# Local attention with V as the stationary operand and the softmax divided before its transposes

**Trace summary.** One profiled execution on the slowest core, in us unless ns is written; L12 is line 12 of the kernel. 1 busy time (PEld: TensorE's weight loads), 2 busy tenths in 40 slices (PEclk: granted clock), 3 DMA queues, 4 the chain that ended last, 5 costly groups with the idle time before them and its releaser, 6 DMA issues.

```text
span 3439.1 us, 70525 instructions
## 1 busy us (share of the span) xinstructions
PE 3307.5 (96%) x21187; PEld 2823.1 (82%) x21202; DVE 2736.3 (80%) x5847; ACT 2003.2 (58%) x3330; POOL 2200.6 (64%) x2727
## 2 busy tenths in 40 slices
PE   7997999999999999999999999999999999999997
PEld 6985788888888888888888888888888888888885
DVE  4666888888788888888888888888888888887884
ACT  4442556656656656656655665665666665655652
POOL 3336766676666666666667666667666667666761
PEclk8568999999999999999999999999999999999999
DMA  4113000012000012100003100003100002000000
GB/s 148 41 42 115 15 23 18 14 59 82 30 14 28 14 34 104 33 14 27 14 32 103 36 15 23 18 14 113 42 14 23 14 2 89 23 0 0 0 0 25
DMA packets 37324, 125.00 MB, mean 36 GB/s; under 512 B 5392, under 2 KB 13200, under 8 KB 36368
## 3 DMA queue, kind: packets, MB, share of 16 engines
q10 hardware_dynamic: 13824, 56.63, 4.5%
q0 software_dynamic: 6528, 37.75, 3.2%
q1 hardware_dynamic: 16784, 28.36, 2.6%
HBM read 82.88 MB, written 39.85 MB: 36 GB/s over the span
## 4 chain that ended last, share of the span: by engine, by line
PE 74%; DVE 12%; issue 9%; ACT 2%; DVEq 1%; POOL 0%; ACTq 0%; DMA 0%; SPq 0%; POOLq 0%
PE bY L466 12%; PE bQK L348 12%; PE bV L437 10%; PE bV L395 8%; PE bPVO L404 8%; PE bSIM L376 6%; PE bV L453 4%; PE bPT L367 3%; PE bTR L481 3%; DVE arena L804 2%; DVE arena L810 2%; DVE arena L784 2%; DVE ss_raw L763 1%; PE bPVO L473 1%; PE bSIM L518 1%
## 5 line engine op out<-in xcount | busy, mean ns | idle before, releaser
L1061 POOL TENSOR_TENSOR arena<-arena,tabB 128x128 f32<-128x128 f32 x1536 | 855.7, 586 | 591.0 <-DVE arena L810 586.8
L1052 POOL TENSOR_TENSOR rq<-ss,neghalf 128x8 f32<-128x8 f32 x384 | 632.1, 1646 | 350.4 <-DVE ss L767 339.5
L348 PE MATMUL bQK<-Wqkv,xT 128*128 128x512 f32 x2304 | 636.8, 412 | 25.1 <-DVE arena L810 19.2
L466 PE MATMUL bY<-zT,W 128*128 128x256 f32 x2112 | 514.6, 385 | 5.9 <-DVE hT L868 5.9
L1068 POOL TENSOR_TENSOR arena<-arena 128x512 f32<-128x512 f32 x384 | 494.3, 1287 | 33.6 <-POOL arena L1061 7.0
L348 PEld LDWEIGHTS bQK<-Wqkv,xT 128*128 128x128 f32 x2304 | 405.4, 189 | 117.4 <-DVE arena L810 25.2
L669 ACT ACT_TABLE_LOAD x280 | 359.2, 1283 | 192.0 <-PE bY L466 188.3
L466 PEld LDWEIGHTS bY<-zT,W 128*128 128x128 f32 x2112 | 386.9, 191 | 52.7 <-issue 8.1
L611 ACT ACTIVATE arena<-bQK 128x512 f32<-128x512 f32 x384 | 229.2, 597 | 330.5 <-PE bQK L348 328.0
L404 PE MATMUL bPVO<-V,PTs 128*128 128x65 f32 x3072 | 388.3, 269 | 8.3 <-ACT PTs L628 7.9
L404 PEld LDWEIGHTS bPVO<-V,PTs 128*128 128x128 f32 x3072 | 374.9, 191 | 15.8 <-ACT PTs L628 15.8
(11 more groups left out here) (137 smaller groups left out, 5775.3 us busy)
## 6 DMA issues: line engine op xcount, KB each, us to landing
split_dram<-unit_split ACTq DMA_DIRECT2D x48, 768.0 KB, 3.3
Wqkv<-split_dram POOLq DMA_DIRECT2D x24, 1536.0 KB, 7.3
unit<-in_wqkv_dram ACTq DMA_DIRECT2D x48, 384.0 KB, 3.1
W<-in_w_dram SPq DMA_DIRECT2D x30, 256.0 KB, 2.7
Wo<-in_wo_dram SPq DMA_DIRECT2D x6, 1024.0 KB, 4.7
W<-in_w_dram SPq DMA_DIRECT2D x6, 768.0 KB, 4.3
out_dram<-y SPq DMA_DIRECT2D x4, 512.0 KB, 3.6
x<-in_x_dram SPq DMA_DIRECT2D x1, 1792.0 KB, 11.6
```

The costliest lines, as they stand in the source:

```text
L348: last = mm(bQK[:], xT[second][:, a, c, :], Wqkv[:, g * KC + c, w, 0:2 * GF], start=t == 0, stop=t == len(terms) - 1)
L466: last = mm(bY[:, a * TOK:(a + 1) * TOK], W1[:, 2 * c1 + a, c, :], zT[:, c, :], start=c == 0, stop=c == KC - 1)
L1052: T(rq[:], ss[:], neghalf[:], ALU.pow).then_inc(rq_ready, 1)
L1061: last = T(dst[:, :, lo:lo + DH // 2], src[:, :, hi:hi + DH // 2], tabB[:, a:a + 1, lo:lo + DH // 2].broadcast_to([P, HG, DH // 2]), ALU.mult)
```

**Starting point.**

| what | value |
|---|---|
| time, median of 3 runs | 3438.89 us |
| span of the profiled execution | 3439.1 us |
| TensorE matmul (PE) busy | 3307.5 us, 96% |
| TensorE weight load (PEld) busy | 2823.1 us, 82% |
| VectorE (DVE) busy | 2736.3 us, 80% |
| ScalarE (ACT) busy | 2003.2 us, 58% |
| GpSimd (POOL) busy | 2200.6 us, 64% |
| granted TensorE clock, most slices | 9 tenths or more |
| share of PE in the chain that ended last | 74% |
| product with V, L404: matmuls, mean of one | 3072, 269 ns |
| exponential, L659: 128x512, mean of one | 631 ns |
| copy of 128x256 from PSUM on ScalarE, L633 | 385 ns |
| reciprocal on VectorE, L793, 1000 to 2500 us | 174 ns |

**Task.**

```python
def attn_layer(x, Wqkv, qs, ksc, Wo):
    q, k, v = jnp.split(x @ Wqkv, 3, -1)          # 16 heads of 64
    q, k = l2norm(q) * qs, l2norm(k) * ksc        # then rotary tables on both
    ...
    sim = jnp.einsum('bhwie,bhwje->bhwij', bq, bk2) * QK_SCALE
    sim = jnp.where(mask, -jnp.finfo(sim.dtype).max, sim)
    attn = jax.nn.softmax(sim, -1)
    out = jnp.einsum('bhwij,bhwje->bhwie', attn, bv2)
    return out.transpose(0, 2, 1, 3).reshape(b, n, INNER) @ Wo

for i in range(DEPTH):                            # DEPTH = 6
    x = attn_layer(shift_tokens(x), ...) + x
    x = ffn_layer(shift_tokens(x), ...) + x
```

**Patch.** The product with V is turned round: V (128 x 64) is the stationary operand and the transposed probabilities (128 x 128) are the moving one. Even heads write the upper 64 partitions of the result and odd heads the lower 64, and the result comes out transposed. So the transposes of O on TensorE, O itself and the column of ones go. The softmax's sum now comes from the exponentials (one instruction a head, with the negated maximum as bias and an accumulated sum), so VectorE's subtraction goes too. VectorE takes the reciprocal of the sums, and GpSimd multiplies the probabilities by it ahead of their transposes. GpSimd's four multiplications with the rotary table become one, and that table is made once a layer. Some buffers are doubled or moved.

```diff
 TensorE
-                        pe.wait_ge(exp_ready, i + 1)
+                        pe.wait_ge(pn_ready, i + 1)
...
-                            last = nc.tensor.transpose(bPT[:, h * P:(h + 1) * P], pr[(k + 1) % 2][:, h, :], ident)
+                            last = nc.tensor.transpose(bPT[:, h * P:(h + 1) * P], pn[(k + 1) % 2][:, h, :], ident)
...
-                            last = mm(bPVO[:, h * 65:h * 65 + 65], PTs[(k + 1) % 2][:, (h % 2) * 2 + h // 2, :], V65[(k + 1) % 4][:, h, :],
-                                      start=True, stop=True)
+                            r0 = DH * (h % 2)
+                            last = mm(bPVO[r0:r0 + DH, (h // 2) * P:(h // 2 + 1) * P], Vs[(k + 1) % 4][:, h, :],
+                                      PTs[(k + 1) % 2][:, (h % 2) * 2 + h // 2, :], start=True, stop=True)
...
-                        pe.wait_ge(on_ready, i + 1)
-                        for j in range(2):
-                            last = nc.tensor.transpose(bPVO[:, j * P:(j + 1) * P], O[(k + 1) % 2][:, j * P:(j + 1) * P], ident)
-                        last.then_inc(ot_done, 1)
 ScalarE: the copy to OTs moves from before the copies of PTs and V to behind them
-                    i = s - 4
-                        act.wait_ge(ot_done, i + 1)
...
+                    i = s - 3
+                        act.wait_ge(pv_done, i + 1)
...
+                        fn(OTs[(k + 5) // GROUPS % 2][:, 2 * g:2 * g + 2, :].rearrange("p c t -> p (c t)"), bPVO[:, 0:GF], ACT.Copy).then_inc(ots_ready, 1)
...
-                        fn(pr[k % 2][:], sc[k % 2][:], ACT.Exp).then_inc(exp_ready, 1)
+                        for h in range(HG):
+                            last = fn(pr[k % 2][:, h, :], masked[k % 2][:, h, :], ACT.Exp, bias=nmx[k % 2][:, h:h + 1],
+                                      accum_out=psums[k % 2][:, h:h + 1])
+                        last.then_inc(exp_ready, 1)
 VectorE
-                        V.tensor_reduce(mx[:], masked[:], axis=AX_X, op=ALU.max).then_inc(mx_ready, 1)
+                        V.tensor_reduce(nmx[k % 2][:], masked[k % 2][:], axis=AX_X, op=ALU.max, negate=True).then_inc(mx_ready, 1)
...
-                        V.reciprocal(rec[:].unsqueeze(2), pv[:, :, DH:DH + 1]).then_inc(rec_ready, 1)
...
-                        V.tensor_tensor(O[(k + 1) % 2][:].rearrange("p (h d) -> p h d", h=HG), pv[:, :, 0:DH],
-                                        rec[:].unsqueeze(2).broadcast_to([P, HG, DH]), ALU.mult).then_inc(on_ready, 1)
...
-                        V.tensor_tensor(sc[k % 2][:], masked[:], mx[:].unsqueeze(2).broadcast_to([P, HG, P]),
-                                        ALU.subtract).then_inc(sub_ready, 1)
 VectorE, behind final_add and ahead of the copy to qkT
+                    i = s - 2
+                    if live(i, TS):
+                        dve.wait_ge(exp_ready, i + 1)
+                        if due(i - 1):
+                            dve.wait_ge(pn_ready, i - 1)
+                        V.reciprocal(rec[k % 2][:], psums[k % 2][:]).then_inc(rec_ready, 1)
 GpSimd: rq, then u2, then the division, then u
-                            for lo, hi in ((0, DH // 2), (DH // 2, 0)):
-                                last = T(dst[:, :, lo:lo + DH // 2], src[:, :, hi:hi + DH // 2],
-                                         tabB[:, a:a + 1, lo:lo + DH // 2].broadcast_to([P, HG, DH // 2]), ALU.mult)
-                        last.then_inc(u2_ready, 1)
+                        T(u2[:].rearrange("p (g z d) -> p g z d", z=2, d=DH // 2),
+                          qn[:].rearrange("p (g z d) -> p g z d", z=2, d=DH // 2)[:, :, ::-1, :],
+                          tabB[:].rearrange("p g (z d) -> p g z d", z=2), ALU.mult).then_inc(u2_ready, 1)
+                    i = s - 2
+                    if live(i, TS):
+                        pool.wait_ge(rec_ready, i + 1)
+                        if due(i - 1):
+                            pool.wait_ge(pt_done, i - 1)
+                        T(pn[k % 2][:], pr[k % 2][:], rec[k % 2][:].unsqueeze(2).broadcast_to([P, HG, P]), ALU.mult).then_inc(pn_ready, 1)
```

More of the change, by code:

```diff
@@ L98, in program @@
         x1 = sb("x1", [P, NB, D])
-        arena = sb("arena", [P, 8, MH * P])
+        arena = sb("arena", [P, 9, MH * P])
         def region(i, heads):
@@ L123, in program @@
         m_rstd = sb("m_rstd", [P, 1])
-        qln = [sb(f"qln{i}", [P, D]) for i in range(2)]
-        cst = [sb(f"cst{i}", [P, D]) for i in range(2)]
+        qln = [arena[:, 8, i * D:(i + 1) * D] for i in range(2)]
+        cst = [arena[:, 8, (2 + i) * D:(3 + i) * D] for i in range(2)]
         V33 = [sb(f"V33_{i}", [P, MH, MD + 1]) for i in range(2)]
@@ L166, in program @@
         tabA = sb("tabA", [P, 2, DH])
-        tabB = sb("tabB", [P, 2, DH])
+        tabB = sb("tabB", [P, 2 * HG, DH])
         qn = half(0, 1)
@@ L172, in program @@
         qkT = [half_by(3, i, 4) for i in range(2)]
-        masked = half_by(6, 0, HG)
-        mx = sb("mx", [P, HG])
-        sc = [half_by(4, i, HG) for i in range(2)]
+        masked = [half_by(6, i, HG) for i in range(2)]
+        nmx = [sb(f"nmx{i}", [P, HG]) for i in range(2)]
         pr = [half_by(5, i, HG) for i in range(2)]
+        psums = [sb(f"psums{i}", [P, HG]) for i in range(2)]
+        rec = [sb(f"rec{i}", [P, HG]) for i in range(2)]
+        pn = [half_by(4, i, HG) for i in range(2)]
         PTs = [sb(f"PTs{i}", [P, HG, P]) for i in range(2)]
[L178 to L181, removed]
+        Vs = [sb(f"Vs{i}", [P, HG, DH]) for i in range(4)]
+        OTs = [region(7, OC), region(8, OC)]
         xs = sb("xs", [P, 2, P])
@@ L210, in program @@
         out_done = sem("out_done")
-        qk_done, v_done, sim_done, pv_done, ot_done, pt_done, tr_done = [
-            sem(n) for n in ("qk_done", "v_done", "sim_done", "pv_done", "ot_done", "pt_done", "tr_done")]
+        qk_done, v_done, sim_done, pv_done, pt_done, tr_done = [
+            sem(n) for n in ("qk_done", "v_done", "sim_done", "pv_done", "pt_done", "tr_done")]
         wo_done, w1_done, w2_done, xt_done, sh_done, zt_done = [
@@ L217, in program @@
         gelu_ready, xts_ready, sh_ready, z_ready = [sem(n) for n in ("gelu_ready", "xts_ready", "sh_ready", "z_ready")]
-        ssr_ready, ss_ready, qn_ready, u1_ready, mx_ready, sub_ready, rec_ready, on_ready = [
-            sem(n) for n in ("ssr_ready", "ss_ready", "qn_ready", "u1_ready", "mx_ready", "sub_ready", "rec_ready", "on_ready")]
+        ssr_ready, ss_ready, qn_ready, u1_ready, mx_ready, rec_ready, pn_ready = [
+            sem(n) for n in ("ssr_ready", "ss_ready", "qn_ready", "u1_ready", "mx_ready", "rec_ready", "pn_ready")]
         h_ready, y1_ready, y_ready, ffo_ready, bst_ready, mv_ready, ve_ready, xn_ready = [
@@ L254, in sweep @@
         def sweep(eng, body):
-            body(0)
+            body(0, fresh=True)
             body(1)
@@ L262, in sweep @@
                 body(base + NPAIR - 1, refill=True)
-                body(base + NPAIR)
+                body(base + NPAIR, fresh=True)
                 body(base + NPAIR + 1)
@@ L268, in sweep @@
                 body(n, split=False, refill=n == (L - 1) * NPAIR - 1)
-            with eng.Fori((L - 1) * NPAIR, NT) as n:
+            body((L - 1) * NPAIR, split=False, fresh=True)
+            with eng.Fori((L - 1) * NPAIR + 1, NT) as n:
                 body(n, split=False)
@@ L334, in transpose_y, with body @@
                 last.then_inc(xt_done, 1)
-            def body(n, split=True, refill=False):
+            def body(n, split=True, refill=False, fresh=False):
                 layer = n // NPAIR
@@ L436, in body @@
                         for c in range(OC):
-                            last = mm(bV[:, 0:D], OTs[:, c, :], Wo[:, c, :], start=c == 0, stop=c == OC - 1)
+                            last = mm(bV[:, 0:D], OTs[1 if k == 3 else 0][:, c, :], Wo[:, c, :], start=c == 0, stop=c == OC - 1)
                         last.then_inc(wo_done, 1)
@@ L611, in body @@
                         fn(sq[:], bQK[:], ACT.Square).then_inc(sq_ready, 1)
-                    i = s - 4
-                    if live(i, TS):
-                        act.wait_ge(ot_done, i + 1)
[L615 to L622, removed]
                     i = s - 3
@@ L632, in body @@
                             act.wait_ge(pv_done, s - 3)
-                        fn(V65[k % 4][:, :, 0:DH], bV[:, 0:GF].rearrange("p (h d) -> p h d", h=HG), ACT.Copy).then_inc(v_ready, 1)
+                        fn(Vs[k % 4][:].rearrange("p h d -> p (h d)"), bV[:, 0:GF], ACT.Copy).then_inc(v_ready, 1)
+                    i = s - 3
+                    if live(i, TS):
+                        g = (k + 1) % GROUPS
+                        G = 2 * n + (k + 5) // GROUPS - 2
+                        act.wait_ge(pv_done, i + 1)
+                        if g == 0 and due(G - 1):
+                            act.wait_ge(wo_done, G - 1)
```

(66 more changed lines are left out.)

2 lines of the change are left out of this document (removed).

**Effect.** Run time went up by 3.6%.

The changed kernel takes 3564.27 us (median of 4 runs, 3553.61 to 3575.03) against 3439.15 us before (3437.22 to 3443.24): a ratio of 1.0355, 95% interval 1.033 to 1.038. It is slower by 125 us. The profiled execution has a span of 3573.3 us. The mean granted TensorE clock is 0.968, and was 0.969 before, so the clock is not the difference.

A forecast was written before the change was run, and what follows sets the result against it. TensorE, busy 96% of the span, was taken to bound the kernel; with the softmax's longer way, a pair changes by 1.5 + 2.0 - 1.3 = +2.2 us, 48 pairs by +105 us: 3540 us, range 3370 to 3640.

The forecast's parts named there:

- three short slots: Slots k = 0, 1, 2: 7.3 to 7.4 us from transposes to transposes against 6.86, 0.5 us longer each, +1.5 us a pair.
- two slots with the second feed-forward product: Slots k = 4, 5: reciprocal behind the final additions, division after it; each about 1.0 us longer, +2.0 us a pair.
- two slots with the output projection: Slots k = 3, 7: they have room and gain 0.65 us each, -1.3 us a pair.
- the remaining slot: Slot k = 6: comes out even, no change.
- The long way to the transposes: Softmax's way to the transposes grows and TensorE waits in order: 7.3 to 7.4 us in a short slot against 6.86.
- the four exponentials: On ScalarE, in the chain from transposes to transposes: taken as some 1.0 us for all four.
- the V product: On TensorE: about 0.85 us with its drain; 0.4 us goes from it if the column halves overlap.
- The reciprocal behind the final additions: On VectorE in slots k = 4, 5: reciprocal waits behind the final additions; each slot about 1.0 us longer.
- the second final addition: On VectorE, ahead of the reciprocal in slots k = 4, 5: taken as 0.84 us alone.
- TensorE's own gain: Less TensorE work, 0.6 to 0.7 us a slot over 384 slots; this alone would give about 3200 us.
- The rival: GpSimd, exponentials and final additions quick enough for most slots to keep half of TensorE's 0.65 us: about 3320 us; faster 0.24.

**Why the prediction was right.**

The time lay in the forecast range and on the forecast side: 3540 us (3370 to 3640) were predicted, 3564 us measured, slower with a chance of 0.70. The mechanism was right, a longer way of the softmax to its transposes that TensorE has to wait for. That the number came so near is in part luck: of the three terms of the sum for a pair of sequences, one came out larger and two much smaller than forecast, and these errors partly cancel.

| term of a pair, us | forecast | measured |
|---|---|---|
| three short slots (k = 0, 1, 2, with neither the output projection nor the second feed-forward product) | +1.5 | +2.54 |
| two slots with the second feed-forward product (k = 4, 5) | +2.0 | +0.72 |
| two slots with the output projection (k = 3, 7) | -1.3 | -0.55 |
| the remaining slot (k = 6) | 0 | +0.11 |
| a pair | +2.2 | +2.82 |

**The main cause.** The kernel became slower because TensorE, which takes its work in order, waits at the transposes of the probabilities for GpSimd's division. The profile after charges 259.0 us to this wait, in 281 waits; before, those transposes waited 0.2 us in all. With TensorE waiting for the exponentials alone, while GpSimd still divided, the kernel took 3416.88 us: 147 us less than the changed kernel and 0.9913 of the kernel before. The loss was 125 us, so this wait is more than all of it.

**The long way to the transposes** was the prediction's main term, and held. It was summed as 7.3 to 7.4 us from transposes to transposes in a short slot against 6.86 us, and measured at 7.56 to 7.65 us. The three short slots of a pair lose 2.54 us together, where 1.5 were forecast; in part because the 6.86 us were the longest of the three slots before (6.66, 6.86, 6.74). The term that was most mis-sized is the four exponentials: about 1.0 us was taken, but in one short slot of the trace after they need 1.65 us, from 1713.29 to 1714.94. They begin 0.39 us apart, which is more than a quarter of the 0.63 us that the one exponential of four heads took before, and the last read of a sum ends 0.09 us behind the last exponential. With one exponential and one sum for the four heads the kernel took 3492.48 us, 72 us less; the exponential then takes 0.72 us. Other terms were taken too long: the division 1.29 us for 1.04, and the V product with its drain 0.85 us for the 0.71 us from its first weight load to the copy. The table load of 1.28 us stood in this chain as forecast, and with the copy of the V product moved from ahead of it to behind the exponentials the kernel took 3520.51 us, 44 us less. (The Trainium skill, page "ScalarE: Activation LUTs", section "What ACT_TABLE_LOAD costs", gives 1283 ns for a load; the trace agrees, 1283 ns on average. It adds a drain of 1380 ns, and that is not seen here: the exponential begins 1.29 us after the load began.)

**The reciprocal behind the final additions** of the feed-forward block was to cost 1.0 us in each of the two slots with the second feed-forward product. The first, k = 4, came out 0.81 us longer; the second, k = 5, did not (8.97 us against 9.06). Two steps failed here. The size of the second final addition was taken as 0.84 us from its mean before; in the kernel after, its mean is 0.425 us. And the slot k = 5 before was taken to hold no wait of TensorE, but it held one of 0.73 us, from that same addition. The rows of the kernel before:

```profile
1732.62 1.29 POOL L1068 TENSOR_TENSOR arena<-arena 128x512 f32<-128x512 f32 x1
1733.09 1.10 DVE L749 TENSOR_TENSOR y<-y,ffo 128x256 f32 x1 [0.20 <-DVE ffo L747]
...
1734.85 0.72 PE L376 MATMUL bSIM<-arena 64*128 64x128 f32 x8 [0.73 <-DVE arena L858]
```

The addition on VectorE (L749) met GpSimd's rotary addition (L1068) and took 1.10 us; VectorE's copy (L858) came behind it, and the similarity product waited for the copy. After the change that wait is gone (0.3 us in the whole run), and TensorE waits 0.51 us for the division in its place. With the reciprocal ahead of the final additions the kernel took 3536.81 us, only 27 us less, because these two slots gained 1.63 us and the next lost 0.77 us: there the division stood behind GpSimd's multiplication with the rotary table. This second chain into the division, by way of the norms that GpSimd computes first (rq), was not in the prediction.

**TensorE's own gain** was put at 0.6 to 0.7 us a slot. It was smaller. With the division not waited for and one exponential, the kernel took 3365.72 us, and some 77 us of waits for other engines were new in it; without them, by estimate, 0.4 us a slot. A short slot without a wait of TensorE (k = 0) took 6.33 us in that kernel and 6.66 us before, 0.33 us less. The mis-sized term is the V product, from which 0.4 us was to go. Its eight weight loads did fall from 0.98 to 0.42 us, as the similarity product let one expect, and the transposes of O are gone, though they had held TensorE's order for 0.22 us (1706.36 to 1706.58) and not for the 0.35 us of their weight loads. But the V product's weight loads begin 0.90 us after those of the V projection, 0.69 us before, and the next product waits 0.17 us behind it. From the V projection's first matmul to the first of the product behind the V product it is 1.49 us (1709.99 to 1711.48) against 1.65 us (1702.93 to 1704.58): 0.16 us less. (The Trainium skill, "TensorEngine Tiling (Array Packing)", section "Key Properties", says that a change of tiling mode drains TensorE. The trace agrees in part: a gap of 0.17 us in the weight loads stands behind the V product in the trace after, and also ahead of the similarity product in both kernels; behind the similarity product and ahead of the V product the timeline marks none.) The two slots with the output projection, forecast to gain 0.65 us each, gained 0.27 and 0.28.

**The rival**, that the quicker parts keep half of TensorE's gain and the kernel reaches about 3320 us, did not come true. Even with the wait for the division taken away it would not have (3416.88 us): ScalarE is then full in two of the three short slots, 6.39 us of 6.87, from the four exponentials and two table loads.

**What to carry to other kernels.**

Work that is taken from the bounding engine is a gain only if the engine still finds its operands ready: add up the chain from one use of a buffer to the next before the busy times. Here TensorE gained 0.3 to 0.4 us a slot, and the short slots, which now wait for the longer chain, grew by 0.8 to 0.9 us. An operation that was done behind a product (the division) and is moved ahead of it moves from the end of the line to its front, however small it is. When one link of such a chain is cut and little comes of it, look in the next slot: with the reciprocal moved ahead of the final additions 0.77 of 1.63 us was given back there, to another chain that ends in the same instruction.

**What the runs showed of the hardware that was not expected.**

The sums that come with the exponentials show as instructions of their own: a read of 188 ns behind each of 1536 exponentials, 288.5 us in all. Most of that lies inside the records of the exponentials: read and exponential begin anew every 0.39 us, and an exponential's record alone is 0.39 us. Four exponentials of 128x128 with their reads took 1.65 us, and one of 128x512 with one read 0.82 us (1593.00 to 1593.82, in the kernel with one exponential). No run separates the price of the reads from that of four instructions in place of one.

Two elementwise operations, one on VectorE and one on GpSimd, both with all operands in SBUF, did not run side by side; the one that began second grew by nearly all that the first still had to do. The division on VectorE took 0.69 us or 1.79 us, as it began 0.11 us ahead of GpSimd's addition or 0.02 us behind. (The Trainium skill, "SBUF — State Buffer", section "SBUF: two separate sides", calls the pair of ports that the two engines share an exclusive lock that the first holds for its whole instruction; the trace agrees to within 0.15 us: the division took 1.10 us more, and the addition had 1.24 us to go when it began.) So 0.1 us in the start of one instruction decided over 1 us in the chain, and the kernel with the division on VectorE had pairs of 65.9 and of 68.7 us.

After one such wait of TensorE, 1.72 us at 739.44, the granted TensorE clock fell for a while, in that kernel. The stretch from 738 to 745 us (us, busy us of each engine with instructions, granted clock, DMA share, GB/s):

```profile
731.00:738.00 7.00, 6.72 (x46) 5.15 (x44) 4.67 (x9) 5.87 (x15) 3.83 (x3) 1.00 0.19 59
738.00:745.00 7.00, 5.56 (x32) 4.48 (x33) 5.81 (x9) 3.93 (x7) 3.78 (x3) 0.76 0.00 0
```

0.76 is a mean of the two levels, 2.4 and 1.2 GHz, and in that stretch six passes of the V projection took 1.65 us instead of 0.97. After another such wait, 1.73 us at 873.80, the clock stayed at 1.00, and the pair took 68.7 us all the same: the meeting of the two operations is enough to make a pair long, and what lowered the clock the first time stays open. The mean clock of the kernel after, 0.968, shows no such loss against 0.969 before.
